# Routed rows of an expert layer: halves of 64 rows with an expert each, by pairs, in place of groups of 128

### What is the reference?

```python
route_prob = softmax(xt @ Ws + bs)              # 9 experts
p, routes = max(route_prob), argmax(route_prob)
h = gelu(einsum('td,edf->tef', xt, W1) + b1)    # 192 -> 768
out = einsum('tef,efd->ted', h, W2) + b2        # 768 -> 192
common = out[:, 0, :]                           # expert 0, every token
sel = out of expert routes[t], token t
final = where(routes == 0, common * (p / p), p * sel + (1 - p) * common)
h = h + final
```

### What was edited?

The packed list is padded per expert to halves of 64 rows in place of groups of 128. 43 halves cover every routing, and two halves in a row make a pair: 22 pairs, the last with one half. The two halves of a pair can have different experts, so each half has its own weights: up weights of all experts are loaded once into SBUF, and VectorE (first half) and ScalarE (second half) copy those of a half's expert to a fixed place (1,152 columns). The down weights of the first half are read from the resident table, those of the second are loaded from DRAM per pair. Up matmuls move 64 columns and make 64 output rows each; down matmuls make the 64 output rows of a half. VectorE adds the bias of the up projection for a half in one instruction over the banks, and ScalarE's GELU is one instruction per pair, where it was six per group with the bias inside. The row buffers grow from 4 to 8 and the base buffers from 4 to 6. The diff, cut to its core:

```diff
-GROUPS = (TOKENS + (EXPERTS - 1) * (P - 1)) // P
+
+HALF = P // 2
+HALVES = (TOKENS + (EXPERTS - 1) * (HALF - 1)) // HALF
+PAIRS = (HALVES + 1) // 2
+GROUPS = 2 * PAIRS
+EXPERT_HALVES = TOKENS // HALF
+
+UNITS = [(n, n + 1) for n in range(0, PAIRS - 2, 2)] + [(PAIRS - 2,), (PAIRS - 1,)]
...
+ROWS_RING = 8
+BASES = 6
...
-        W1R = [cut(WCOLS) for _ in range(RING)]
-        XTF = [cut(2 * P) for _ in range(RING)]
-        XF = [cut(ROW) for _ in range(RING)]
-        YR = [cut(D) for _ in range(RING)]
-        BASE = [cut(D) for _ in range(4)]
+        W1ALL = cut(EXPERTS * WCOLS)
+        W1 = W1ALL[:, 0:WCOLS]
+        HB = [cut(DFF) for _ in range(2)]
...
+        WUP = [XN2T[:, i * WCOLS:(i + 1) * WCOLS] for i in range(4)] + [QK[:, i * WCOLS:(i + 1) * WCOLS] for i in range(4)]
+
+        WDOWN = [XN2[:, i * W2_COLS:(i + 1) * W2_COLS] for i in range(3)] + [H[:, 0:W2_COLS]]
...
+        XTF = [cut_k(2 * P) for _ in range(RING)]
+        XF = [cut_k(ROW) for _ in range(ROWS_RING)]
+        YR = [cut_k(D) for _ in range(RING)]
+        BASE = [cut_k(D) for _ in range(BASES)]
...
+        def up_weights(n, h):
+            return WUP[n % RING * 2 + h]
+
+        def halves_of(n):
+            return range(2 if 2 * n + 1 < HALVES else 1)
+
+        def halves_before(n):
+            return min(2 * n, HALVES)
...
-                if n >= RING:
-                    sp.wait_ge(ffn_t_done, n - RING + 1)
-                sp.dma_start(XF[n % RING], packed[n * P:(n + 1) * P]).then_inc(xr_in[n % RING], 16)
-
-            def load_group_up(n):
-                if n >= RING:
-                    sp.wait_ge(f1_done, 2 * (TILES + n - RING + 1))
-                expert = sp.value_load(GROUP_EXPERT[0:1, n:n + 1], min_val=0, max_val=EXPERTS - 1)
-                load_up(W1R[n % RING], expert, w1_in[n % RING])
...
+                if n >= ROWS_RING:
+                    sp.wait_ge(ffn_t_done, n - ROWS_RING + 1)
+                sp.dma_start(XF[n % ROWS_RING], packed[n * P:(n + 1) * P]).then_inc(xr_in[n % ROWS_RING], 16)
+
+            def load_down_weights(n):
+
+                if 2 * n + 1 < HALVES:
+                    if n >= RING:
+                        sp.wait_ge(y_done, TILES + 2 * (n - RING + 1))
+                    elif n == RING - 1:
+                        sp.wait_ge(base_ready, TILES)
+                    expert = sp.value_load(GROUP_EXPERT[0:1, 2 * n + 1:2 * n + 2], min_val=0, max_val=EXPERTS - 1)
+                    sp.dma_start(WDOWN[n % RING], w2[:, bass.ds(expert * W2_COLS, W2_COLS)]).then_inc(down_w_in[n % RING], 16)
+
+
+            sp.wait_ge(pv_done, FOURS)
+            sp.wait_ge(h_plus_xn, TILES)
+            for r in range(2):
+                sp.wait_ge(v_stored[r], 16 * (TILES // 2))
+            for e in range(1, EXPERTS):
+                load_up(e, e + 1, up_w_in)
             for t in range(BASES_FIRST):
                 store_base(t)
-            for n in range(2, RING):
-                load_group_up(n)
             sp.wait_ge(scattered, 16 * TILES)
             for n in range(2):
                 load_group(n)
             sp.dma_start(SLOT_ROWS[:, :].rearrange("p (g w) -> p g w", w=2),
                          packed.rearrange("(g p) w -> p g w", p=P)[:, :, D:ROW]).then_inc(slot_rows_in, 16)
+            sp.wait_ge(groups_ready, 1)
             for n in range(2, RING):
+                load_group(n)
+            for n in range(2):
+                load_down_weights(n)
                 load_group(n)
             for t in range(BASES_FIRST, TILES):
                 store_base(t)
-            for n0 in range(RING, GROUPS, 2):
-                pair = range(n0, min(n0 + 2, GROUPS))
-                for n in pair:
-                    load_group(n)
-                for n in pair:
-                    load_group_up(n)
-            for ring4 in range(4):
-                sp.wait_ge(out_stored[ring4], 16 * len(range(ring4, TILES, 4)))
+            for n in range(2, PAIRS):
+                if n + RING < PAIRS:
+                    load_group(n + RING)
+                load_down_weights(n)
...
-            def group_up(ns):
-                for n in ns:
-                    pe.wait_ge(w1_in[n % RING], 48 * (n // RING + 1))
-                    pe.wait_ge(ffn_xt, n + 1)
-                    if n == 1:
-                        pe.wait_ge(y_used, TILES)
-                    up_wide(TILES + n, XTF[n % RING], W1R[n % RING], group_banks(n), TILES + n - 2 if n != 1 else None)
-                for n in ns:
-                    up_rest(XTF[n % RING], W1R[n % RING], group_banks(n))
-
-            def group_down(n):
-                expert = pe.value_load(GROUP_EXPERT[0:1, n:n + 1], min_val=0, max_val=EXPERTS - 1)
+            def group_wide(n):
+
+                pe.wait_ge(ffn_xt, n + 1)
+                if n == 0:
+                    pe.wait_ge(gelu_done, 2 * TILES)
+                elif n == 1:
+                    pe.wait_ge(y_used, TILES)
+                else:
+                    pe.wait_ge(half_biased, halves_before(n - 1))
+                banks, x = group_banks(n), XTF[n % RING]
+                for h in halves_of(n):
+                    pe.wait_ge(up_w_copied[h], n + 1)
+                    for c in range(FC):
+                        g, at = c // (FC // 2), c % (FC // 2) * P
+                        for b in range(2):
+                            pe.matmul(half(banks, g)[b * HALF:(b + 1) * HALF, at + h * HALF:at + (h + 1) * HALF],
+                                      up_weights(n, h)[:, c * P + b * HALF:c * P + (b + 1) * HALF], x[:, h * HALF:(h + 1) * HALF],
+                                      start=h == 0 and at == 0, stop=False, skip_group_check=True)
+
+            def group_narrow(n):
+                banks, x = group_banks(n), XTF[n % RING]
+                for h in halves_of(n):
+                    for c in range(FC // 2):
+                        at = c * P
+                        for b in range(2):
+                            for g in range(2):
+                                rows = slice(g * DB, g * DB + DB)
+                                last = pe.matmul(half(banks, g)[b * HALF:(b + 1) * HALF, at + h * HALF:at + (h + 1) * HALF],
+                                                 up_weights(n, h)[rows, DFF + at + b * HALF:DFF + at + (b + 1) * HALF],
+                                                 x[rows, P + h * HALF:P + (h + 1) * HALF],
+                                                 start=False, stop=True, skip_group_check=True)
+                                if c == FC // 2 - 1 and b == 1:
+                                    last.then_inc(half_up_done, 1)
+
+            def first_expert(n):
+                return pe.value_load(GROUP_EXPERT[0:1, 2 * n:2 * n + 1], min_val=0, max_val=EXPERTS - 1)
+
+            def group_down(n, expert, then_load=()):
+
                 if n >= 2:
-                    pe.wait_ge(y_used, TILES + n - 1)
-                down(TILES + n, HTR[n % RING], expert, qk_bank if n % 2 else conv_bank)
-
-            for n0 in range(0, GROUPS, 2):
-                pair = range(n0, min(n0 + 2, GROUPS))
-                for n in range(n0 + 2, min(n0 + 4, GROUPS)):
+                    pe.wait_ge(y_used, TILES + halves_before(n - 1))
+                pe.wait_ge(pair_gelu_done, n + 1)
+                if 2 * n + 1 < HALVES:
+                    pe.wait_ge(down_w_in[n % RING], 16 * (n // RING + 1))
+                to = qk_bank if n % 2 else conv_bank
+                loaded = []
+                for c in range(FC):
+                    if c == 1:
+                        loaded = [first_expert(m) for m in then_load]
+                    for h in halves_of(n):
+
+                        w = WDOWN[n % RING][:, c * D:(c + 1) * D] if h else W2[:, bass.ds((expert * FC + c) * D, D)]
+                        last = pe.matmul(to[h * HALF:(h + 1) * HALF, 0:D], HTR[n % RING][:, c * P + h * HALF:c * P + (h + 1) * HALF],
+                                         w, start=c == 0, stop=c == FC - 1)
+                        if c == FC - 1:
+                            last.then_inc(y_done, 1)
+                return loaded
+
+            def unit_down(u, experts):
+                loaded = []
+                for n, expert in zip(UNITS[u], experts):
+                    loaded += group_down(n, expert, UNITS[u + 1] if n == UNITS[u][-1] and u + 1 < len(UNITS) else ())
+                return loaded
+
+            experts = [first_expert(n) for n in UNITS[0]]
+            for u, unit in enumerate(UNITS):
+                for n in UNITS[u + 1] if u + 1 < len(UNITS) else ():
                     transpose_group(n)
-                group_up(pair)
-                if n0 >= 2:
-                    for n in (n0 - 2, n0 - 1):
-                        group_down(n)
-            for n in range(GROUPS - 2 + GROUPS % 2, GROUPS):
-                group_down(n)
+                for n in unit:
+                    group_wide(n)
+                for n in unit:
+                    group_narrow(n)
```

(198 more changed lines are left out.)

36 lines of the change are left out of this document (13 added, 23 removed).

### What does the profiler show before the change?

The page is one execution under the profiler, slowest core; times in us unless marked ns, Lnnn a source line. Parts: engine busy times, 40 slices in busy tenths (PEclk is TensorE's granted clock), DMA queues, the critical chain, the costliest instruction groups (busy, mean ns, idle before and its releaser), DMA issues.

```text
span 368.9 us, 9462 instructions
## 1 busy us (share of the span) xinstructions
PE 348.1 (94%) x3275; PEld 322.1 (87%) x3275; DVE 171.6 (47%) x517; ACT 159.2 (43%) x507; POOL 175.0 (47%) x234
## 2 busy tenths in 40 slices
PE   4889999999999999998889999999999999999992
PEld 4678798899999999988879999999999999999991
DVE  3566778888888864654423475212121111111121
ACT  1122232333333357576634533445754444555430
POOL 1567797977776765343121037700133333333334
PEclk9999999999999999999989999999999999999997
DMA  8825476899655311101000018751877767677310
GB/s 269 280 91 149 137 224 180 262 211 292 176 174 175 135 48 49 36 16 38 0 2 0 3 37 272 227 117 48 231 202 182 171 162 196 156 175 169 77 19 0
DMA packets 39591, 49.70 MB, mean 135 GB/s; under 512 B 9788, under 2 KB 31305, under 8 KB 39545
## 3 DMA queue, kind: packets, MB, share of 16 engines
q1 hardware_dynamic: 34521, 43.39, 40.2%
q0 software_dynamic: 5024, 5.72, 8.4%
HBM read 39.84 MB, written 10.27 MB: 136 GB/s over the span
## 4 chain that ended last, share of the span: by engine, by line
PE 87%; DMA 3%; ACT 3%; DVE 2%; issue 1%; SPq 1%; POOL 1%; POOLq 1%; DVEq 0%
PE up_banks L592 12%; PE conv_bank L479 9%; PE up_banks L600 7%; PE score_banks L609 7%; PE conv_bank L609 7%; PE score_banks L542 7%; PE qk_bank L609 6%; PE score_banks L592 4%; PE vo_bank L558 4%; PE turn_bank L484 2%; DMA ARENA<-in_patches 2%; PE score_banks L600 2%; PE turn_bank L502 2%; PE qk_bank L520 2%; PE qk_bank L521 2%; PE conv_bank L570 1%
## 5 line engine op out<-in xcount | busy, mean ns | idle before, releaser
L1241 POOL DMA_INDIRECT out<-ARENA,SLOT_ROWS x25 | 38.6, 1546 | 85.8 <-DVE ARENA L1140 54.2
L479 PE MATMUL conv_bank<-ARENA 128*128 128x192 f32 x216 | 40.9, 341 | 8.0 <-DMA ARENA<-in_conv_w 5.3
L784 ACT ACTIVATE HT<-up_banks,B1T 128x128 f32<-128x128 f32 x108 | 29.8, 375 | 39.5 <-PE up_banks L600 39.5
L479 PEld LDWEIGHTS conv_bank<-ARENA 128*128 128x128 f32 x216 | 36.4, 198 | 9.5 <-DMA ARENA<-in_conv_w 5.3
L1193 POOL TENSOR_TENSOR ARENA<-ARENA,R 108x768 f32<-108x768 f32 x16 | 23.9, 1495 | 38.5 <-DVE R L915 38.4
L1138 DVE TENSOR_TENSOR ARENA<-conv_bank,B 128x192 f32<-128x192 f32 x13 | 4.6, 358 | 68.8 <-PE conv_bank L609 68.8
L592 PE MATMUL up_banks<-XN2T,W 128*128 128x128 f32 x216 | 28.3, 283 | 3.0 <-DVE QK L961 3.0
L592 PEld LDWEIGHTS up_banks<-XN2T,W 128*128 128x128 f32 x216 | 27.0, 197 | 3.9 <-DVE QK L961 3.9
L609 PE MATMUL score_banks<-W,HT 128*128 128x192 f32 x156 | 28.6, 333 | 0.3 <-issue 0.3
L1181 POOL TENSOR_TENSOR ARENA<-QK,GM 128x432 f32<-128x432 f32 x32 | 28.8, 921 | 0.0
L1231 POOL DMA_INDIRECT packed_tokens<-XN,SLOT x18 | 17.8, 991 | 22.0 <-DVE SLOT L1044 16.8
(11 more groups left out here) (168 smaller groups left out, 783.3 us busy)
## 6 DMA issues: line engine op xcount, KB each, us to landing
ARENA<-in_w SPq DMA_DIRECT2D x25, 384.0 KB, 3.2
ARENA<-in_patches SPq DMA_DIRECT2D x18, 384.0 KB, 3.3
ARENA<-v_rows SPq DMA_DIRECT2D x48, 108.0 KB
W<-in_w SPq DMA_DIRECT2D x9, 576.0 KB, 6.1
ARENA<-in_w_rest SPq DMA_DIRECT2D x50, 96.0 KB, 3.7
packed_tokens<-ZERO POOLq DMA_DIRECT2D x1, 2425.0 KB, 16.3
ARENA<-packed_tokens SPq DMA_DIRECT2D x25, 97.0 KB, 3.5
v_rows<-ARENA SPq DMA_DIRECT2D x18, 96.0 KB, 2.1
```

What stands on the lines that cost most here:

```text
L479: last = pe.matmul(conv_bank[:, 0:D], PT[t % 2][:, c * P:c * P + P], CW[:, c * D:c * D + D], start=c == 0, stop=c == KC - 1)
L784: last = act.activation(h[:, to:to + P], half(banks, g)[:, c * P:c * P + P], ACT.Gelu, bias=b1[:, bias:bias + 1])
L1241: pool.indirect_dma_start(out, bass.IndirectOffsetOnAxis(ap=SLOT_ROWS[:, 2 * n + 1:2 * n + 2].bitcast(I32), axis=0), YR[n % RING], None, b ...
```

### How long did it take before?

| what | value |
|---|---|
| median of 3 runs | 374.06 us |
| the profiled execution: its own time | 370.74 us |
| its span | 368.9 us |
| TensorE busy | 348.1 us, 94% |
| VectorE, ScalarE, GpSimd busy | 171.6, 159.2, 175.0 us |
| TensorE in the chain that ended last | 87% |
| mean granted TensorE clock | 0.99 |
| DMA traffic | 49.70 MB, mean 135 GB/s |

### What was expected?

TensorE was taken to bound the routed stage: up, down and transposes sum to 4.8 to 5.4 us per pair, 103 to 116 us in all against about 106 us before. That gave 377 us, range 369 to 388 us.

### Faster or slower?

The edit saved 1.0% of the run time.

| what | before | after |
|---|---|---|
| median | 370.65 us (14 runs) | 367.31 us (14 runs) |
| ratio | | 0.9898, 95% interval 0.9869 to 0.9926 |
| profiled execution | 370.74 us | 367.32 us |
| span | 368.9 us | 365.5 us |
| TensorE busy, matmul records | 348.1 us, 3275 | 343.0 us, 4949 |

The change makes the kernel 1.0% faster, about 3.3 us. More runs of the kernel before gave it a median of 370.65 us, 3.4 us under that of its first three runs.

A forecast was written before the change was run, and what follows sets the result against it.

The forecast's parts named there:

- The wide part: Routed stage, up matmuls: 48 wide records per pair (before 12), put at 27 to 33 ns each.
- the down part: Routed stage: 24 down records per pair at 81 ns if two column tiles overlap, 1.95 us again.
- The 0 to 2 us of new waits at the start: Start of the routed stage: allowance for new waits, 0 to 2 us, with the up weights loaded earlier.
- the narrow part: Routed stage, up matmuls: 48 narrow records per pair (before 12), put at 27 to 33 ns each.
- I take 27 to 33 ns for the 96 up records: Routed stage, wide and narrow up matmuls of a pair: weight loads limit small tiles, 2.6 to 3.2 us.
- 25 groups fill about 106 us, up to 357.84 us: Routed stage before the change: TensorE's groups at 4.37 us each, a few shorter, about 106 us.
- The sum of 103 to 116 us: Routed stage after the change: 21.5 pairs' work at 4.8 to 5.4 us per pair; -3 to +10 us.
- 377 us: Whole kernel: the predicted time, range 369 to 388 us; slower by over 1% was given chance 0.42.

### Why was the prediction wrong?

**The cause of the outcome.** The time of the routed stage is TensorE's time per block times the number of blocks. Three groups fewer in the kernel before, with nothing else changed, gave 357.36 us against 370.17 us, 12.8 us; two pairs more in the changed kernel gave 376.79 us against 367.31 us, with a wide interval, and a stage 8.9 us longer in the traces. The change goes from 25 groups at 4.38 us (109 us) to 21.5 pairs at 4.78 us (103 us). That is 6 to 7 us less, and a bit under half of it is lost again: TensorE stands still for 1.94 and 0.34 us in the first units, and at the last, half-full pair it waits for GELU (0.44 us) and its half down part has nothing beside it (12 records in 1.9 us, where a full pair has 24 in about 2.0 us). In the two profiled executions, the stage at full clock is 3.1 us shorter (109.0 and 105.9 us), close to the 3.3 us between the medians, 1.0%.

**What was right.** TensorE sets the end of the stage before and after. Tiles of 64 columns do run side by side, which made the second expert of a pair cheap: with the down matmuls of the two experts one after the other, the kernel took 383.2 us in a single run, and its down parts half as long again (6.16 us for two pairs, 4.08 us interleaved). The wide part was put at 27 to 33 ns a record and took 31 ns, the down part at 81 ns and took 85 ns. VectorE, ScalarE and the loads stayed under TensorE's time. The 0 to 2 us of new waits at the start were 2.3 us, slightly more than allowed.

**What failed: the narrow part.** The step "I take 27 to 33 ns for the 96 up records" gave the narrow records the rate of the wide ones. They took 16 ns where nothing held them up and about 20 ns on average (1.97 us for the two pairs of a unit), so 0.9 to 1.1 us a pair in place of 1.3 to 1.6 us. The step read the attention stage (records with weights of 108 columns at 48 ns, of 64 columns at 33 ns) as the pace of weight loads in small tiles, whichever tiles they are; 27 ns for 64 columns is 0.42 ns a column. But in both of those rows two tiles take turns, by row halves or by column halves, and so they do in the wide part. The narrow matmuls take turns over two row halves and two column halves, four tiles. With wide weights of 128 columns and 64 moving ones, in one tile, a record took 110 ns, 0.86 ns a column and twice the 0.42, and the kernel 387.09 us. With narrow weights of 128 columns in two row tiles it took 56 to 62 ns and the kernel 374.08 us; with 64 columns in four tiles 16 ns.

The Trainium skill, "TensorE: Matmul & The Clock Gate", section "LDWEIGHTS (loading the stationary operand)", puts a weight load at the number of columns over 1.2, in ns, whatever the rows, which makes an estimate of 107 ns for 128 columns. The 110 ns measured with one tile agree.

An estimate that comes near all these rows: a record takes about 0.85 ns times the larger of weight columns and moving columns, divided by the tiles that take turns. It gives 109 ns for a wide record of the group before (measured 112) and 82 ns for the down records of a pair (81 to 88), but is low for the small ones: 27 ns for the wide records of a pair (29 to 32), 27 ns for the 33 ns of the attention stage, and 14 ns for the narrow records (15 to 18). It is fitted to these rows, and no run was made to test it. Nor is it shown that four narrow tiles run at once all the time: issued with the row halves apart, the narrow part of a unit slowed from 1.56 to only 1.74 us.

**What failed: the length of the stage before.** "25 groups fill about 106 us, up to 357.84 us" took the end from the chain of waits, which left TensorE after the first of three last down projections. VectorE's last bias add waited for TensorE until 361.88 us, so the stage took 109 us, and 25 x 4.38 would have said so. The sum of 103 to 116 us was compared with a figure 3 us too small; against 109 us it would have been -6 to +7 us, midpoint zero. With the measured pair of 4.78 us in place of 5.1 us it is -6 us: the narrow part is 0.46 us a pair cheaper than its midpoint, and wide part, down part and transposes together 0.2 us dearer. Of these 6 us the new gaps and the last, half-full pair take about half.

**The number itself.** 377 us was worked out from 374.06 us, the median of three runs. The kernel before has a median of 370.65 us over 14 runs, so part of the distance to 367.31 us comes from there. Moved by these 3.4 us, the range of 369 to 388 us would have held 367.31 us. That would not have made the working right: the forecast was a ratio of 1.008 and the measured one is 0.990, on the other side.

**What the gaps are stays partly open.** They go when TensorE has fewer instructions: with half the narrow matmuls, or half the wide ones, the 1.94 us are gone, and with half the narrow ones no gap is left in the stage. The kernel before had 3275 matmul records and 27 transfers of instructions of about 16 KB, the changed one has 4949 and 40. The number of instructions alone doesn't decide it: with the same 4949 records, the largest gap was 0.66 us with the narrow part's row halves apart, and 0.57 us with the down part's two experts apart, where the slower down parts left no gap in the narrow parts of the later units. Nearly all gaps come in the narrow part, where records follow each other fastest. All this fits instructions that arrive too late for that pace, but no run changed only their number or only how they arrive, so it isn't shown; nor is it shown why the first units lose 1.7 to 1.9 us in some executions and 0.6 us in others, and later units up to 0.7.

### What carries over to other kernels?

Before halving the rows of a block, halve its weight columns too and put both halves side by side: with 64 moving columns, weights of 128 columns cost 110 ns a record and the kernel 387.09 us; split ones, twice as many, cost 31 ns each and the kernel 367.31 us. Estimate a small matmul by the larger of weight and moving columns, divided by the number of tiles at work (for the smallest ones that came out up to a fifth too low here), and check how many tiles were at work in the row that the rate is taken from. Padding saved is worth its number of blocks times the block's time in the steady stretch, and the new block must be priced as carefully as the saving: here 3.5 blocks fewer were worth 15 us, and 0.4 us more on each of 21.5 gave back 9 us.

### What did the runs show of the hardware that was not expected?

- TensorE overlaps tiles that are not neighbours in the program. With 12 records of one row half ahead of 12 of the other, the narrow part of two pairs took 1.74 us in place of 1.56 us; by my estimate it would be 2.6 us (96 records at 27 ns) without overlap between row halves. With 12 long down records per column tile in a row, 48 took 6.16 us, between the 4.08 us of interleaved ones and the 7.8 us of 48 records at 163 ns. Worked out per change of tile, 3 to 4.5 record times are won in both.
- Records of different tiles can start out of program order: with the down halves apart, a record of the next pair started at 310.22 us, before one of this pair's at 310.38 us. The Trainium skill, "TensorE: Matmul & The Clock Gate", section "The mechanism", says that matmuls start and end in program order. The starts of this trace differ, and for them the measurement decides; the ends in a trace are modelled.
- A dense stream of small matmuls meets a limit other than the array: the narrow part of two pairs took 1.8 to 2.2 us from the third time on and 1.56 us the first time, with gaps that no wait in the profile explains. With slower down parts between them, later narrow parts took 1.56 us each.
